# Transformer layer kernel on one core: attention loop with one full-array block a pair, a float32r output projection split by GpSimd and VectorE, and input casts in the loop

**Profile.** One profiled execution on the slowest core, in us unless ns is written; L12 is line 12 of the kernel. 1 busy time (PEld: TensorE's weight loads), 2 busy tenths in 40 slices (PEclk: granted clock), 3 DMA queues, 4 the chain that ended last, 5 costly groups with the idle time before them and its releaser, 6 DMA issues. The chain is left out here.

```text
span 1112.0 us, 18199 instructions
## 1 busy us (share of the span) xinstructions
PE 1034.1 (93%) x6387; PEld 635.4 (57%) x6387; DVE 673.1 (61%) x871; ACT 630.7 (57%) x1141; POOL 791.4 (71%) x535
## 2 busy tenths in 40 slices
PE   4636899896999999999999999999999999999997
PEld 4536899794555555555555555555555555555554
DVE  7493355343566666666656656666666666656665
ACT  3734666563655556555665565556556555655562
POOL 0364688850677777777788777877887787688875
PEclk9968999998999999999999999999999999999999
DMA  7701122121011111112111111111111112111111
GB/s 228 190 1 37 53 68 66 49 65 36 6 25 24 24 25 27 27 32 50 27 25 43 25 25 24 45 25 24 25 43 27 27 32 51 27 25 43 25 24 43
DMA packets 56596, 46.95 MB, mean 42 GB/s; under 512 B 10992, under 2 KB 45120, under 8 KB 56512
## 3 DMA queue, kind: packets, MB, share of 16 engines
q1 hardware_dynamic: 52160, 36.91, 12.9%
q0 software_dynamic: 4352, 8.92, 3.2%
HBM read 20.64 MB, written 8.91 MB: 27 GB/s over the span
## 5 line engine op out<-in xcount | busy, mean ns | idle before, releaser
L916 DVE TENSOR_REDUCE nmax<-m_ps 128x2 f32<-128x1024 f32 x256 | 311.2, 1216 | 98.1 <-PE m_ps L730 97.3
L854 ACT ACTIVATE e_sb<-st_ps 128x1024 f32<-128x1024 f32 x256 | 248.8, 1023 | 132.1 <-PE st_ps L724 129.0
L1012 POOL TENSOR_TENSOR e_sum<-e_sum,e_sb 128x1024 f32<-128x1024 f32 x126 | 299.9, 2380 | 25.9 <-ACT e_sb L854 16.1
L741 PE MATMUL o_ps<-e_sb,v_sb 128*64 128x512 f32 x1024 | 247.9, 605 | 0.0
L1012 POOL TENSOR_TENSOR e_sum<-e_sb 128x1024 f32<-128x1024 f32 x63 | 150.6, 2390 | 46.0 <-ACT e_sb L854 45.2
L1038 POOL TENSOR_TENSOR o_sb<-o_sb,r_rows 128x512 f32<-128x512 f32 x62 | 78.2, 1283 | 121.2 <-DMA r_rows<-r_inv 121.2
L922 DVE RECIPROCAL r_inv<-g_ps 128x256 f32<-128x256 f32 x62 | 108.5, 1751 | 51.5 <-PE g_ps L778 51.5
L741 PEld LDWEIGHTS o_ps<-e_sb,v_sb 128*64 128x64 f32 x1024 | 62.2, 136 | 113.9 <-issue 74.3
L927 DVE SCALAR_TENSOR_TENSOR q_lo<-st_ps,bias_all,q_hi 128x512 fp32r<-128x512 f32 x64 | 48.0, 751 | 128.9 <-ACT q_hi L885 128.9
L730 PE MATMUL m_ps<-k_hi,q_hi 64*128 64x512 f32 x512 | 115.9, 448 | 3.7 <-DVE nmax L916 2.7
L551 POOL DMA_INDIRECT exp_x_blk<-xn_rows,slot_token x72 | 81.6, 1134 | 37.3 <-PE exp_x_ps L486 22.5
(11 more groups left out here) (214 smaller groups left out, 1661.2 us busy)
## 6 DMA issues: line engine op xcount, KB each, us to landing
r_rows<-r_inv SPq DMA_DIRECT2D x248, 64.0 KB, 2.0
y_rows<-exp_y_blk SPq DMA_DIRECT2D x36, 128.0 KB
pre_w_in<-in_w_v SPq DMA_DIRECT2D x16, 256.0 KB, 5.0
pre_xn<-in_x SPq DMA_DIRECT2D x4, 512.0 KB, 5.9
xn_rows<-pre_xn SPq DMA_DIRECT2D x4, 512.0 KB, 7.2
x_in<-in_x SPq DMA_DIRECT2D x8, 256.0 KB, 3.1
out<-out_sb SPq DMA_DIRECT2D x7, 256.0 KB, 2.6
exp_x_blk<-xn_rows,slot_token POOLq DMA_INDIRECT x72, 2.9
```

The source lines that it names most:

```text
L741: last = nc.tensor.matmul(o_ps[rows], v_sb[:, p // 4 % 3, kc, c0:c0 + HD], e_sb[:, i % 4, head], start=kc == 0, stop=kc == 3)
L854: nc.scalar.activation(e_sb[:, i % 4], st_ps[:, s % 2 * 2:s % 2 * 2 + 2], ACT.Exp).then_inc(exp_done, 1)
L916: nc.vector.tensor_reduce(nmax[:, p % 2, qt, 0:P:HD], m_ps[:], axis=AX.X, op=ALU.max, negate=True).then_inc(max_done, 1)
L1012: nc.gpsimd.tensor_tensor(e_sum[:, p % 4], first, e_sb[:, i % 4], ALU.add).then_inc(e_added, 1)
```

**Timings so far.**

- median of three runs: 1114.61 us (1113.82 to 1114.85)
- the profiled execution: 1113.91 us
- span in the trace: 1112.0 us
- TensorE (PE) busy: 1034.1 us, 93%
- GpSimd (POOL) busy: 791.4 us, 71%
- VectorE (DVE) busy: 673.1 us, 61%
- ScalarE (ACT) busy: 630.7 us, 57%
- mean granted TensorE clock: 0.984 of full speed
- PE busy, 360 to 850 us: 490 of 490 us

**Computes.**

```python
x = L0_attn_x                     # (8, 512, 128)
xn = _layernorm(x, axis=-1)
# attention of xn
Q, K, V = (xn @ W.T + b).reshape(B, N, H, HD)      # H=16, HD=64
scores = einsum('bnhd,bmhd->bhnm', Q, K) * (SCALE * adaptive_scale)
w = softmax(scores, axis=-1)
attn = einsum('bhnm,bmhd->bnhd', w, V)
y = xn + (attn @ Wo.T + bo)
attn_out = layernorm(y) * gamma + beta
# experts of xn: softmax gate, top 2 of 8, W2(silu(W1 x)) summed over the chosen
x = x + attn_out + ffn_out
```

**Change tried.** Pairs get ready one step earlier (maxima for two pairs ahead, projections for three), so the loop starts at -3, and q and k have four buffers. All full-array work of a pair stands in one block at `h == 0`: transposes, values, projections and, every second pair, the output projection; `h == 1` goes from the products with the values, and every second pair the group sums, straight into the next pair. The output projection takes six float32r passes for two pairs: GpSimd makes `o_hi` behind its multiply, VectorE makes `o_lo` at the end of the odd pair, and `wo_parts` is split once. The first eight value blocks go into the step -2 and the pairs 0 to 3. The float32r parts of x are made for two batches in the expert stage and for the other six in the loop, with three buffers.

```diff
--- before.py
+++ after.py
...
-                    if b >= 12 and b % 2 == 0 and (b - 12) // 2 < 3 * NPAIR:
+                    if b >= 12 and b % 2 == 0 and (b - 12) // 2 < 2 * NPAIR + 2:
...
-        q_hi, q_lo = sb("q_hi", [P, 3, N], F32R), sb("q_lo", [P, 3, N], F32R)
-        k_hi, k_lo = sb("k_hi", [P, 3, N], F32R), sb("k_lo", [P, 3, N], F32R)
+        q_hi, q_lo = sb("q_hi", [P, 4, N], F32R), sb("q_lo", [P, 4, N], F32R)
+        k_hi, k_lo = sb("k_hi", [P, 4, N], F32R), sb("k_lo", [P, 4, N], F32R)
...
+        o_hi, o_lo = sb("o_hi", [P, 2, N], F32R), sb("o_lo", [P, 2, N], F32R)
+        wo_parts, wo_split, o_high, o_low = sb("wo_parts", [P, 2, NPAIR, P], F32R), sem("wo_split"), sem("o_high"), sem("o_low")
...
-        q_ps, k_ps, v_ps, shift_ps, wo_ps, yT_ps = st_ps[:, 2], g_ps[:], st_ps[:, 2], st_ps[:, 3], st_ps[:, 3], st_ps[:, 0]
-
...
+        q_ps, k_ps, v_ps, shift_ps, wo_ps, yT_ps = st_ps[:, 2], g_ps[:], st_ps[:, 1], st_ps[:, 0], st_ps[:, 3], m_ps[:, 0]
...
+        def pe_first_values(pe, i):
+            below(pe, v_ready, i - 1)
+            values(st_ps[:, i % 2], i).then_inc(v_mm, 1)
+
         def pe_half(pe, p, h):
...
-            if pair_ok(p + 1):
+            if pair_ok(p + 2):
                 if h == 0:
-                    pe.wait_ge(q_high, p + 2)
-                    pe.wait_ge(k_high, p + 2)
-                pe_maxima(pe, p + 1, s)
+                    pe.wait_ge(q_high, p + 3)
+                    pe.wait_ge(k_high, p + 3)
+                else:
+                    below(pe, y_copied, (p - 3) // NPAIR)
+                pe_maxima(pe, p + 2, s)
+                if p == -2:
+                    pe_first_values(pe, s)
             if pair_ok(p):
                 if h == 0:
                     pe.wait_ge(q_low, p + 1)
                     pe.wait_ge(k_low, p + 1)
+                else:
+                    pe.wait_ge(shift_ready, min(p + 2, PAIRS))
+                    pe.wait_ge(v_ready, v_count(min(p + NPAIR, PAIRS - 1)))
                 below(pe, exp_done, i - 1)
-                if h == 1:
-                    below(pe, y_copied, (p - 3) // NPAIR)
                 pe_scores(pe, p, s)
                 below(pe, exp_done, i)
-                if h == 0:
-                    pe.wait_ge(v_ready, min(p + 8, PAIRS))
-                else:
-                    pe.wait_ge(q_low, min(p + 3, PAIRS))
+                pe.wait_ge(q_low, min(p + 3 + h, PAIRS))
+                if h == 1:
+                    if p < 4:
+                        pe.wait_ge(v_ready, v_count(p + 4))
                     below(pe, y_added, (p - 2) // 2)
                 pe_scores(pe, p, s + 1)
-            if pair_ok(p + 1):
-                pe_maxima(pe, p + 1, s + 1)
+            if pair_ok(p + 2):
+                pe_maxima(pe, p + 2, s + 1)
+                if p == -2:
+                    pe_first_values(pe, s + 1)
...
             if h == 1 and p % 2 == 0 and pair_ok(p - 1):
                 pe.wait_ge(e_added, 3 * p)
-                pe.wait_ge(k_low, min(p + 3, PAIRS))
+                pe.wait_ge(k_low, min(p + 4, PAIRS))
...
-            if h == 0 and pair_ok(p + 2):
...
-                project(q_ps, p + 2, 0).then_inc(q_mm, 1)
...
-                below(pe, r_done, (p - 1) // 2 * 2)
-                project(k_ps, p + 2, 1).then_inc(k_mm, 1)
...
-                for n in range(2):
-                    last = nc.tensor.matmul(wo_ps, t.wo[:, (p - 4 + n) % NPAIR], o_sb[:, (p - 4 + n) % 4], start=n == 0, stop=n == 1)
-                last.then_inc(wo_mm, 1)
-            if h == 1 and pair_ok(p + 1):
...
-                below(pe, y_added, (p - 2) // 2)
+            if h == 0 and pair_ok(p + 1):
+                if p == -1:
+                    pe.wait_ge(consts_ready, 1)
+                    pe.wait_ge(consts_set, 6)
+                    pe.wait_ge(v_ready, 4)
+                below(pe, exp_done, i + 1)
                 pe.wait_ge(max_done, 4 * p + 8)
                 for qt in range(QT):
                     last = nc.tensor.transpose(shift_ps[:, qt * P:qt * P + P], nmax[:, (p + 1) % 2, qt], t.ident[:])
                 last.then_inc(shift_mm, 1)
-            if h == 1 and pair_ok(p) and pair_ok(p + NPAIR):
+            if h == 0 and pair_ok(p) and pair_ok(p + NPAIR):
+                if p % NPAIR == 0 and p > 0:
+                    pe.wait_ge(x_split, p // NPAIR * 2)
+                pe.wait_ge(exp_done, i + 1)
                 values(v_ps, p + NPAIR).then_inc(v_mm, 1)
+            b = finishing(p, 3)
...
+            if h == 0 and pair_ok(p + 3):
+                below(pe, exp_done, i + 2)
+                below(pe, q_low, p + 3)
...
+                below(pe, k_low, p + 3)
+                below(pe, r_done, (p - 1) // 2 * 2)
+                project(k_ps, p + 3, 1).then_inc(k_mm, 1)
+            if h == 0 and p % 2 == 0 and pair_ok(p - 4):
+                pe.wait_ge(o_high, p - 2)
+                pe.wait_ge(o_low, p - 2)
+                pe.wait_ge(wo_split, 2)
+                pe.wait_ge(exp_done, min(i + 2, 4 * PAIRS))
+                for n in range(2):
+                    w = wo_parts[:, :, (p - 4 + n) % NPAIR]
+                    nc.tensor.matmul(wo_ps, w[:, 0], o_hi[:, n], start=n == 0, stop=False)
+                    nc.tensor.matmul(wo_ps, w[:, 1], o_hi[:, n], start=False, stop=False)
+                    last = nc.tensor.matmul(wo_ps, w[:, 0], o_lo[:, n], start=False, stop=n == 1)
+                last.then_inc(wo_mm, 1)
+            if h == 0 and 0 <= p < 4:
+                pe.wait_ge(exp_done, i + 2)
+                values(wo_ps, p + 4).then_inc(v_mm, 1)
...
                 act_exp(act, 4 * p + 2 * h + 1)
+            if p == -2:
+                act_first_values(act, 2 * h)
+                act_first_values(act, 2 * h + 1)
             if h == 0 and pair_ok(p - 1):
                 act.wait_ge(pv_done, 4 * p)
-                below(act, wo_mm, (p - 5) // 2 + 1)
+                below(act, o_low, p - 4)
...
+            if h == 0 and pair_ok(p + 1):
+                act.wait_ge(shift_mm, p + 2)
+                below(act, st_done, 4 * p)
+                nc.scalar.activation(shift[:, (p + 1) % 2], shift_ps, ACT.Copy).then_inc(shift_ready, 1)
+            if h == 0 and pair_ok(p) and pair_ok(p + NPAIR):
+                act.wait_ge(v_mm, v_count(p + NPAIR))
+                below(act, pv_done, p // 4 * 16)
+                nc.scalar.activation(v_to(p + NPAIR), v_ps, ACT.Copy).then_inc(v_ready, 1)
...
+            if h == 0 and pair_ok(p + 3):
...
-            if pair_ok(p + 1):
-                dve_maxima(dve, p + 1, 2 * h)
+            if pair_ok(p + 2):
+                dve_maxima(dve, p + 2, 2 * h)
             if h == 0 and p % 2 == 1 and pair_ok(p - 2):
                 dve_reciprocal(dve, (p - 3) // 2, 1)
-            if h == 1 and pair_ok(p + 2):
-                dve_low(dve, p + 2, k_lo, k_hi, k_ps, 1, k_high, k_low)
-            if pair_ok(p + 1):
-                dve_maxima(dve, p + 1, 2 * h + 1)
+            if h == 1 and pair_ok(p + 3):
+                dve_low(dve, p + 3, k_lo, k_hi, k_ps, 1, k_high, k_low)
+            if pair_ok(p + 2):
+                dve_maxima(dve, p + 2, 2 * h + 1)
             if h == 1 and p % 2 == 0 and pair_ok(p - 1):
                 dve_reciprocal(dve, (p - 2) // 2, 0)
-            if h == 0 and pair_ok(p + 2):
-                dve_low(dve, p + 2, q_lo, q_hi, q_ps, 0, q_high, q_low)
+            if h == 0 and pair_ok(p + 3):
+                dve_low(dve, p + 3, q_lo, q_hi, q_ps, 0, q_high, q_low)
+
+            if h == 1 and p % 2 == 1 and pair_ok(p - 2) and p < LAST:
+                for n in range(2):
+                    dve.wait_ge(o_high, p - 2 + n)
+                    below(dve, wo_mm, (p - 3) // 2)
+                    nc.vector.tensor_tensor(o_lo[:, n], o_sb[:, (p - 3 + n) % 4], o_hi[:, n], ALU.subtract).then_inc(o_low, 1)
...
                 for n in range(2):
                     o = o_sb[:, (p - 3 + n) % 4]
                     nc.gpsimd.tensor_tensor(o, o, r_rows[:, n], ALU.mult).then_inc(o_ready, 1)
+                    if p < LAST:
+                        pool.wait_ge(o_ready, p - 2 + n)
+                        below(pool, wo_mm, (p - 3) // 2)
+                        nc.gpsimd.tensor_copy(o_hi[:, n], o).then_inc(o_high, 1)
...
+            b = p // NPAIR + 2
+            if h == 0 and 0 <= p and b < B and p % NPAIR in (1, 4):
+                xh, xl = x_parts(b)
+                if p % NPAIR == 1:
+                    below(pool, k_mm, NPAIR * (b - 2))
+                    nc.gpsimd.tensor_copy(xh, t.yacc[:, b * N:b * N + N]).then_inc(x_split, 1)
+                else:
+                    pool.wait_ge(x_split, 2 * b - 3)
+                    nc.gpsimd.tensor_tensor(xl, t.yacc[:, b * N:b * N + N], xh, ALU.subtract).then_inc(x_split, 1)
...
-            for p in range(-2, PAIRS):
+            for p in range(-3, PAIRS):
...
-                for i in range(8):
-                    below(pe, v_ready, i - 1)
```

(84 more changed lines are left out.)

**After the run.** The edit cost 20.8% of the run time.

The changed kernel takes 1346.47 us (1343.77 to 1347.80) against 1114.21 us measured beside it: a ratio of 1.208, 95% interval 1.206 to 1.211, so 232 us slower. The prediction said slower, 1213 us with a range from 1160 to 1258; the time lies 88 us above that range.

A forecast was written before the change was run, and what follows sets the result against it. The prediction took TensorE, with no idle time to speak of in the attention loop, as the bound. It summed 1114.6 + 114 us of stalls - 25 of savings and some 10 for semaphore hops to 1213 us, range 1160 to 1258.

The forecast's parts named there:

- The chain: End of the odd pair: GpSimd's multiplies and casts, VectorE's subtraction and next maximum end at 17.5 us, stalling TensorE 3.0 us.
- A smaller stall: Second maxima matmul, due 2.2 us later, waits for VectorE's reciprocal plus maximum, 1.76 + 1.23 us: 0.8 us a cycle.
- a subtraction near 0.7 us: VectorE's subtraction of o_hi at the end of the odd pair, counted at about 0.7 us within the 3.0 us stall.
- GpSimd's casts: Two casts of 1.03 us each, counted in the work before VectorE's next maximum at 17.5 us.
- the stall was priced at its own length: TensorE in the attention loop: any wait put into its order is paid in full, together 3.8 us in each of 30 cycles.
- The savings: TensorE: output projection about 0.4 us less for each of 30, 12 us; one full-array block a pair, 13 us.
- the single full-array block: One entry into and exit from full-array work a pair goes: an estimated 0.2 us, 64 times, 13 us.
- the semaphores: Semaphore hops that come with the two added waits on VectorE: some 10 us in all.

**Why the direction was right and the size was not.**

**The main cause.** The kernel became 232 us slower because VectorE, which works in program order, got two subtractions (`o_lo`) that wait for GpSimd's cast `o_hi` ahead of the next row maximum, which TensorE needs. TensorE stalls 4.8 us there in a typical cycle of two pairs and then runs at the lower clock level for some microseconds. With the wait taken away and all instructions kept (the subtractions read constants in place of o), the kernel took 1149.0 us in place of 1346.5; with the whole split of o into `o_hi` and `o_lo` taken out, 1126.2 us. About half of the stall is the chain that the wait puts into VectorE's order, the other half the length of the subtractions beside GpSimd: with one operand of the subtraction moved to PSUM, so that this length went and the wait stayed, 2.3 us of stall were left.

**The chain was read rightly.** The prediction let the transfer of the rows fix the start of GpSimd's multiply, and VectorE's order turn multiply, cast and subtraction into a stall. Both held: the multiply was put 11.0 us after the reciprocal and started 10.95 us after it; TensorE was to need the maximum 14.5 us after the reciprocal and asked for it after 14.4. A smaller stall, of the maxima matmul that waits for reciprocal and maximum, was put at 0.8 us and measured 0.85.

**First failed step: "a subtraction near 0.7 us".** The size of VectorE's subtraction came from an addition with one operand in PSUM (692 ns). The subtraction has both in SBUF, and it took 1.76 us beside GpSimd's multiply and 2.82 us beside GpSimd's sum, each time ending some 0.5 us after that instruction. With one operand in PSUM, in the same place and with the same wait, it took 0.69 us and the kernel 1242.5 us: 104 us less, with what the clock gave back. With both operands in SBUF and GpSimd idle, two of them took 1.28 us together. The Trainium skill, SBUF — State Buffer, section "Who interferes with whom", says that a VectorE instruction with two SBUF inputs contends with a GpSimd instruction that reads SBUF, and that the port pair they share is an exclusive lock; the trace agrees, in both directions (GpSimd's second cast took 0.95 us in place of 0.61). GpSimd's casts were put at 1.03 us each and took 0.61 and 0.95, which gave back 0.5 us; the second subtraction alone added 2.1 us. So the stall was 4.8 us, where 3.0 were forecast.

**Second failed step: the stall was priced at its own length.** The forecast counted the idle time and nothing for the clock. Behind the stall the granted clock was 0.50 (1.2 GHz) for 5.8 us, and the stretch from the late maxima matmul to the next half took 9.15 us (803.28 to 812.43). With the output projection put back to its two float32 matmuls, and so without the large stall, the same stretch took 6.57 us (721.63 to 728.20) with a projection that is 0.36 us longer, so 6.21 us is its length at the full clock: 2.9 us a cycle for the clock. With the stall filled by matmuls whose results nobody uses, the clock stayed near 1.00 and the kernel took 1281.0 us, 66 us less, although it did more. The Trainium skill, TensorE: Matmul & The Clock Gate, section "HAM oscillation — how this bites in real kernels", tells of a matmul loop whose waits for DMA let the clock fall, so that each next step starts slow; the trace agrees, with 0.50 behind the stall, which here is a wait for VectorE.

**The savings were small and about right.** The output projection fell from 1.81 to 1.45 us (726.39 to 728.20 in the kernel with it put back, 810.98 to 812.43 in the changed one), 0.36 us where 0.4 were forecast. What is left for the single full-array block is 0.19 us a pair, where 0.2 were estimated; it was not measured alone, and that the two agree so closely may be luck.

**The sum.** For one cycle: 4.8 + 0.85 us of stalls, 2.9 us of clock, less 0.38 and 0.36 us of savings, is 7.8 us; the cycle grew by 7.9 us. Thirty such cycles make 234 us, and 232 were measured; from the first group-sum matmul to the last, thirty cycles took 1012.4 us in the trace, where they took 777.3 before. The forecast had 3.8 us of stalls, 0.3 us for the semaphores and no clock, less 0.8. The parts that the runs gave back (197 us without the wait, 104 us with the operand in PSUM, 66 us with the stall filled) overlap and don't add up.

**What stays open.** Without the wait the kernel still took 35 us more than before. Its cycle grew by 0.84 us, 25 us in thirty; two stalls of 0.84 and 0.56 us less the savings of 0.74 make 0.66 of that. How the rest divides between GpSimd's load and the subtractions was not tried. Nor was the subtraction put behind the next pair's maxima.

**What to carry to other kernels.**

Before an engine that others wait for gets a new instruction, ask what that instruction waits for and what stands behind it in the queue: here the change cost 232 us with the wait, and 35 when the same number of instructions did not wait. Price an instruction by a row with its operands in the same memories and the same neighbour at work, since two SBUF operands beside GpSimd made 0.69 us into 2.29. And when a stall falls on TensorE in a loop that held the full clock, add what the next stretch costs at the lower level: here 2.9 us behind a stall of 4.8.

**What the hardware showed unexpectedly.**

A record's busy time holds the time in which VectorE is kept out: the subtraction counts as 1.76 or 2.82 us of work, while about 0.5 us of it came after GpSimd's instruction had ended, and with GpSimd idle two of its kind took 1.28 us together. And matmuls of no use made a kernel faster, by 66 us of 1346, because they kept the granted clock near 1.00.
